# Banded attention in blocks of 127 queries with key 0 inside each key tile, and probabilities as the stationary operand

### What is the reference?

```python
mask = ((cols <= rows) & (rows - cols <= 128)) | (rows < 1) | (cols < 1)   # window 128, key 0 and query 0 global
xn = layernorm(x)                                     # x: (8, 2048, 1024)
Q, K, V = heads(xn @ Wq.T + bq), heads(xn @ Wk.T + bk), heads(xn @ Wv.T + bv)   # 16 heads of 64
attn = softmax(where(mask, Q @ K.T / 8, -1e9))
att = merge(attn @ V) @ Wo.T + bo
flat = xn.reshape(-1, 1024)
hard = one_hot(argmax(flat @ W_router + router_bias), 2)     # one of two experts per token
shared = silu(flat @ Sg) * (flat @ Su) @ Sd                  # hidden size 2048
routed = the chosen expert's silu(flat @ Wg) * (flat @ Wu) @ Wd, weighted
return x + att + routed + shared
```

### What was edited?

A step has now two tiles of keys at a distance of 127. Queries are taken in blocks of 127 (and one of 15) behind query 0, so there are 17 tiles. Each query block sees its own tile (128 keys, `Kp` and `V` at 127 times the block) and the tile before, a copy (`KA`, `VA`) of 127 keys whose row 127 is key 0. The matmuls for key 0 alone are gone. A score matmul has 128 columns. In PV the masked probabilities are the stationary operand and V with one column of ones for each head (65 columns) is streamed, so numerators and sums come out with queries on partitions; VectorE takes the reciprocals of the sums and multiplies, TensorE transposes two blocks, ScalarE copies the result into `aTh`. GpSimd makes the key copies. V goes from PSUM through three staging tiles to DRAM, and from there into both layouts; these stores are GpSimd's, the loads SyncE's.

```diff
+    own = (p <= j + 1).astype(np.float32)
+    back = np.where(p == 127, 1.0, p >= j).astype(np.float32)
+    back0 = np.where(p == 0, 0.0, back).astype(np.float32)
+    first = np.concatenate([own, back0, own, back], axis=1)
+    rest = np.concatenate([own, back, own, back], axis=1)
...
+    V = part(hTr, 16384, [NB, 1040])
+    VA_AT = [(0, part(hTr, 51744, [6, 1040])), (6, part(hTr, 0, [7, 1040])), (13, part(e3, 0, [3, 1040]))]
+    vst = [part(e0, 4096 + 1040 * i, [8, 65]) for i in range(3)]
...
+    KA = [part(e3, 8192, [16, 128]), part(e1, 4096, [16, 128])]
...
-            elif key[0] == "e":
-                it, c = key[1:]
-                lo = 256 if c == 0 else 0
-                pe.wait_ge(k0_vec.sem, k0_vec.at("k", it))
-                pe.wait_ge(fill_vec.sem, fill_vec.at("q", it, c))
-                mm = pe.matmul(bank[:, lo:512], K0z[it % 2][:], Qp[it % 2][:, 512 * c + lo:512 * (c + 1)],
...
+        def k_own(it, kt, rows):
+            if kt == NB - 1:
+                return K16[it % 2][rows, :]
+            return Kp[it % 2][rows, QB * kt:QB * kt + 128]
+
+        def queries(it, b, rows):
+            n = 15 if b == NB - 1 else 128
+            return Qp[it % 2][rows, QB * b + 1:QB * b + 1 + n]
...
             if G == 0:
                 pe.wait_ge(v_vec.sem, v_vec.at(NT - 1))
             else:
                 pe.wait_ge(exp_act.sem, exp_act.at(2 * G - 1))
-            if s % 2 == 0:
-                pe.wait_ge(fill_vec.sem, fill_vec.at("k", it, s // 2))
-                if s == 0:
-                    pe.wait_ge(fill_vec.sem, fill_vec.at("q", it, 0))
-            elif s < 7:
-                pe.wait_ge(fill_vec.sem, fill_vec.at("q", it, s // 2 + 1))
-            for kt in (2 * s, 2 * s + 1):
-                n = 256 if kt < 15 else 128
+            pe.wait_ge(fill_vec.sem, fill_vec.at("k", it, k_chunk(QB * (2 * s + 2))))
+            pe.wait_ge(fill_vec.sem, fill_vec.at("q", it, k_chunk(QB * (2 * s + 3) + 1)))
+            if s == 0:
+                pe.wait_ge(ka_pool.sem, ka_pool.at("first", it))
+            elif s == 4:
+                pe.wait_ge(ka_pool.sem, ka_pool.at("second", it))
+            elif s == 7:
+                pe.wait_ge(ka_pool.sem, ka_pool.at("own", it))
+            for u in range(4 if s < 7 else 5):
+                kt, b = 2 * s + u // 2, 2 * s + (u + 1) // 2
+                lo = 128 * u if u < 4 else 399
+                n = 15 if b == NB - 1 else 128
                 for hh in range(2):
                     rows = slice(64 * hh, 64 * hh + 64)
-                    mm = pe.matmul(pb[hh][:, 256 * (kt % 2):256 * (kt % 2) + n], Kp[it % 2][rows, 128 * kt:128 * (kt + 1)],
-                                   Qp[it % 2][rows, 128 * kt:128 * kt + n], start=True, stop=True)
+                    k = KA[it % 2][rows, kt, :] if u % 2 else k_own(it, kt, rows)
+                    mm = pe.matmul(pb[hh][:, lo:lo + n], k, queries(it, b, rows), start=True, stop=True)
             mm.then_inc(sc_mm.sem, sc_mm.tick(G))
...
         def pv(G):
             it, s = divmod(G, 8)
             P = [pt[(2 * G + hh) % NPT] for hh in range(2)]
 
-            def stationary(kt, hh):
-                return V[:, kt, 192 * it + 64 * hh:192 * it + 64 * hh + 128]
-
+            def part_of(u):
+                kt, b = 2 * s + u // 2, 2 * s + (u + 1) // 2
+                lo = 128 * u if u < 4 else 399
+                n = 15 if b == NB - 1 else 128
+                c, slot = (8 * it + b // 2, b % 2) if b < NB - 1 else (8 * it + 7, 2)
+                rows = VA(kt) if u % 2 else V[:, kt, :]
+                for hh in range(2):
+                    first = hh == 0 and ((s == 0 and u == 0) or (u == 3 and s < 7))
+                    mm = pe.matmul(chunk_bank(c)[0:n, 130 * slot + 65 * hh:130 * slot + 65 * hh + 65],
+                                   P[hh][:, lo:lo + n], rows[:, 130 * it + 65 * hh:130 * it + 65 * hh + 65],
+                                   start=first, stop=False, skip_group_check=True)
+                return mm
+
+            ih = it // 4
             if G == 0:
                 pe.wait_ge(rt_vec.sem, rt_vec.at("dhl"))
-                pe.wait_ge(set_pool.sem, set_pool.at("V"))
-            if G == 8 * 4:
-                pe.wait_ge(fill_vec.sem, fill_vec.at("v", NT - 1))
+            if G % 32 == 0:
+                pe.wait_ge(vk_in[ih].sem, 48)
+            if it % 4 == 0 and s % 2 == 0:
+                g = s // 2
+                pe.wait_ge(vb_in[ih][g].sem, 32 if g == 3 else 16)
+                pe.wait_ge(va_in[ih][g].sem, 32 if g in (1, 3) else 16)
             if s == 0 and G >= 3:
-                pe.wait_ge(nrm_vec.sem, nrm_vec.at(G - 3))
+                pe.wait_ge(at_act.sem, at_act.at(G - 3))
             pe.wait_ge(msk_vec.sem, msk_vec.at(2 * G))
             pe.wait_ge(msk_pool.sem, msk_pool.at(2 * G + 1))
-            for hh in range(2):
-                pe.matmul(chunk_bank(G)[:, 256 * hh:256 * hh + 256], stationary(2 * s, hh), P[hh][:, 0:256],
-                          start=(s == 0 and hh == 0), stop=False, skip_group_check=True)
-            for hh in range(2):
-                mm = pe.matmul(chunk_bank(G)[:, 256 * hh + 128:256 * hh + 256], stationary(2 * s + 1, hh),
-                               P[hh][:, 256:384], start=False, stop=(s == 0), skip_group_check=True)
-            if s >= 1:
-                if s == 1:
-                    pe.wait_ge(v0_in[it // 4].sem, 32)
-                    pe.wait_ge(fill_act.sem, fill_act.at("e", it, 0))
-                elif s % 2 == 0:
-                    pe.wait_ge(fill_act.sem, fill_act.at("e", it, s // 2))
-                for hh in range(2):
-                    mm = pe.matmul(chunk_bank(G)[:, 256 * hh:256 * hh + 256], V0[:, it, hh, :],
-                                   E0[it % 2][:, 256 * s:256 * (s + 1)],
-                                   start=False, stop=True, skip_group_check=True)
+            part_of(0)
+            part_of(1)
+            mm = part_of(2)
+            if s == 7:
+                part_of(3)
+                mm = part_of(4)
             mm.then_inc(pv_mm.sem, pv_mm.tick(G))
             if s < 7:
                 if G >= 2:
-                    pe.wait_ge(nrm_vec.sem, nrm_vec.at(G - 2))
-                for hh in range(2):
-                    pe.matmul(chunk_bank(G + 1)[:, 256 * hh:256 * hh + 128], stationary(2 * s + 1, hh),
-                              P[hh][:, 384:512], start=(hh == 0), stop=False, skip_group_check=True)
+                    pe.wait_ge(at_act.sem, at_act.at(G - 2))
+                part_of(3)
+
+        def turn(c):
+            pe.wait_ge(nrm_vec.sem, nrm_vec.at(c))
+            bank = chunk_bank(c).bitcast(BF16)
+            for slot in range(2):
+                mm = pe.transpose(bank[:, 128 * slot:128 * slot + 128], aN[c % 2][:, slot, :], ident[:])
+            if c % 8 == 7:
+                mm = pe.transpose(bank[:, 256:271], aN[c % 2][0:15, 2, :], ident[0:15, 0:15])
+            mm.then_inc(at_mm.sem, at_mm.tick(c))
...
         for G in range(NDS):
             scores(G)
+            if G >= 2:
+                turn(G - 2)
             for key, i, last in STEPS[G][0]:
                 fill(key, i, last)
             if G >= 1:
                 pv(G - 1)
             for key, i, last in STEPS[G][1]:
                 fill(key, i, last)
+        turn(NDS - 2)
...
         def v_evac(nt, ih, bank):
-            return v.tensor_tensor(v_dst(nt, ih).rearrange("p a (b c) -> p a b c", b=3)[:, :, 0:3:2, :],
-                                   bank.rearrange("p (a b c) -> p a b c", a=4, b=2),
-                                   bvb[:, 512 * ih:512 * (ih + 1)].rearrange("p (a b c) -> p a b c", a=4, b=2),
-                                   ALU.add)
+            return v.tensor_tensor(vst[vk(nt, ih) % 3][:, :, 0:64], bank.rearrange("p (a b) -> p a b", a=8),
+                                   bvb[:, 512 * ih:512 * (ih + 1)].rearrange("p (a b) -> p a b", a=8), ALU.add)
+
+        def v_free(nt, ih):
+            k = vk(nt, ih)
+            if k == 0:
+                v.wait_ge(set_pool.sem, set_pool.at("vst"))
+            if k >= 3:
+                before = k - 3
+                v.wait_ge(v_out[before % 3].sem, 16 * (before // 3 + 1))
...
         def normalize(c):
-            it, cc = divmod(c, 8)
-            bank = chunk_bank(c)
-            R = rec[c % 2]
-            v.wait_ge(den_act.sem, den_act.at("rec", c))
-            if c == 0:
-                v.wait_ge(xn_out[0].sem, 64)
-                v.wait_ge(xn_out[1].sem, 64)
-            v.tensor_mul(aTh[it // 4][0:64, it % 4, 256 * cc:256 * (cc + 1)], bank[0:64, 0:256], R[0:64, :])
-            v.tensor_mul(aTh[it // 4][64:128, it % 4, 256 * cc:256 * (cc + 1)], bank[64:128, 256:512], R[64:128, :]).then_inc(
-                nrm_vec.sem, nrm_vec.tick(c))
+            v.wait_ge(pv_mm.sem, pv_mm.at(c))
+            if c >= 2:
+                v.wait_ge(at_mm.sem, at_mm.at(c - 2))
```

(246 more changed lines are left out.)

83 lines of the change are left out of this document (32 added, 51 removed).

### What did one profiled run look like?

The page is one execution under the profiler, slowest core; times in us unless marked ns, Lnnn a source line. Parts: engine busy times, 40 slices in busy tenths (PEclk is TensorE's granted clock), DMA queues, the critical chain, the costliest instruction groups (busy, mean ns, idle before and its releaser), DMA issues.

```text
span 1065.7 us, 19362 instructions; the slowest of 8 cores (1050.9 to 1065.7 us)
## 1 busy us (share of the span) xinstructions
PE 1016.9 (95%) x6843; PEld 587.1 (55%) x6843; DVE 449.3 (42%) x859; ACT 408.6 (38%) x706; POOL 276.1 (26%) x292
## 2 busy tenths in 40 slices
PE   3899999999999999999999999999999999998995
PEld 1454454445554444444444444688999989743442
DVE  3756676688742221221111111345555555523331
ACT  4656666688841111111011200033233332643652
POOL 2133335554310000010234422120000000156662
PEclk9999999999999999999999999999999999998998
DMA  8692112133029832210344455144655534196441
GB/s 247 175 215 54 21 22 21 18 45 61 2 54 163 140 60 41 40 21 1 90 137 148 139 126 152 60 82 117 120 104 100 101 76 80 16 174 208 147 139 50
DMA packets 33964, 100.30 MB, mean 94 GB/s; under 512 B 7504, under 2 KB 7632, under 8 KB 31184
## 3 DMA queue, kind: packets, MB, share of 16 engines
q0 software_dynamic: 16384, 66.38, 31.9%
q1 hardware_dynamic: 17200, 32.15, 10.1%
q10 hardware_dynamic: 288, 0.52, 0.2%
HBM read 124.20 MB, written 21.53 MB: 137 GB/s over the span
## 4 chain that ended last, share of the span: by engine, by line
PE 91%; DVE 3%; issue 2%; ACT 2%; DMA 1%; SPq 0%; ACTq 0%; another core or an unknown queue 0%; POOL 0%; DVEq 0%; POOLq 0%
PE pb L588 11%; PE pb L578 11%; PE pb L610 11%; PE pb L511 10%; PE pb L547 10%; PE pb L357 10%; PE pb L522 9%; PE pb L544 5%; PE pb L363 3%; PE pb L412 2%; PE pb L331 2%; DMA hT<-x 1%; PE pb L433 1%; PE pb L369 1%; PE pb L445 1%
## 5 line engine op out<-in xcount | busy, mean ns | idle before, releaser
L1093 ACT ACTIVATE hT<-pb 128x256 bf16<-128x256 f32 x135 | 50.2, 372 | 214.1 <-PE pb L578 205.4
L357 PE MATMUL pb<-xr,e 128*128 128x512 bf16 x512 | 129.9, 380 | 1.7 <-DVE e L705 1.7
L588 PE MATMUL pb<-xr,e 128*128 128x256 bf16 (+1 forms) x1008 | 128.9, 268 | 2.2 <-issue 2.2
L578 PE MATMUL pb<-xr,e 128*128 128x256 bf16 (+1 forms) x1008 | 128.5, 268 | 1.1 <-issue 1.1
L511 PE MATMUL pb<-xr,gur 128*128 128x512 bf16 x512 | 119.8, 379 | 0.5 <-DVE e L740 0.5
L610 PE MATMUL pb<-xr,hT 128*128 128x512 bf16 x480 | 111.7, 386 | 5.7 <-ACT xr L1087 4.4
L547 PE MATMUL pb<-e,hT 128*128 128x512 bf16 x512 | 115.7, 379 | 0.0
L522 PE MATMUL pb<-xr,gur 128*128 128x512 bf16 x448 | 105.8, 379 | 0.0
L1142 POOL TENSOR_TENSOR misc<-misc 128x512 bf16<-128x512 bf16 x64 | 73.5, 1149 | 124.0 <-ACT misc L1040 123.7
L1061 ACT ACTIVATE hT<-pb 128x512 bf16<-128x512 f32 x64 | 38.1, 597 | 167.9 <-PE pb L511 167.9
L885 DVE TENSOR_TENSOR hT<-hT,pb 128x512 bf16<-128x512 bf16 x56 | 38.5, 688 | 151.3 <-PE pb L522 151.2
(11 more groups left out here) (168 smaller groups left out, 1279.9 us busy)
## 6 DMA issues: line engine op xcount, KB each, us to landing
e<-GUr POOLq DMA_DIRECT2D x16, 1024.0 KB, 10.3
gur<-GUs POOLq DMA_DIRECT2D x16, 512.0 KB, 7.6
misc<-x SPq DMA_DIRECT2D x32, 256.0 KB, 3.2
z<-misc SPq DMA_DIRECT2D x32, 256.0 KB
hT<-x SPq DMA_DIRECT2D x10, 512.0 KB, 7.1
e<-Wqk POOLq DMA_DIRECT2D x8, 512.0 KB, 8.1
e<-Ds POOLq DMA_DIRECT2D x2, 2048.0 KB, 22.2
e<-Dr POOLq DMA_DIRECT2D x8, 512.0 KB, 12.1
```

Of the source, the lines that this page charges most:

```text
L357: mm = pe.matmul(bank[:], wqk[it % 2][:, 0 if kind == "q" else 1, i, :], xnT[:, i, 512 * n:512 * (n + 1)], start=(i == 0), stop=(i == 7))
L578: mm = pe.matmul(pb[GB[n % 4]][:, 0:width], wts[:, 0, td, :], xs(td, cols.start, cols.stop), start=(td == 0), stop=(td == 7))
L588: mm = pe.matmul(pb[UB[n % 4]][:, 0:width], wts[:, 1, td, :], xs(td, cols.start, cols.stop), start=(td == 0), stop=(td == 7))
```

### What were the times without the change?

| | |
|---|---|
| time, median of 3 runs | 1070.18 us (1065.63 to 1074.63) |
| the profiled execution's own time | 1067.54 us |
| its span, slowest of 8 cores | 1065.7 us (1050.9 to 1065.7) |
| busy: TensorE, its weight loads | 1016.9 us (95%), 587.1 us (55%) |
| busy: VectorE, ScalarE, GpSimd | 449.3, 408.6, 276.1 us |
| granted TensorE clock, the 8 cores | 0.989 to 0.994 |

### Did it help?

Change in run time: +10.9%.

| | before | after |
|---|---|---|
| median of 10 runs | 1068.11 us | 1185.43 us |
| ratio | 1 | 1.109 (95% interval 1.105 to 1.112) |
| span of core 2 in the profiled run | 1060.8 us | 1190.4 us |
| its first score matmul | 79.65 us | 101.25 us |
| from there to the first gate matmul | 217.2 us | 318.6 us |

Of the 129.6 us between the two spans, 21.6 lie ahead of the attention stage, 101.4 in it and 6.6 behind it. Core 2 is read throughout; after the change it is, with core 1, the slowest.

The account below looks back on a forecast made before the run. The prediction took TensorE to bound the attention stage. From 1070 us it took 23 us of gain and added 6 us (3 for transpose waits, 3 for V through DRAM and key copies), giving 1053 us, range 1042 to 1069.

Parts of the forecast that it names:

- V now goes through DRAM ahead of the stage, and GpSimd stores V and copies keys between its masks: 3 us.: Ahead of and in the attention stage: V's way through DRAM and GpSimd's stores and key copies were allowed 3 us.
- The gain is 0.36 us a step.: TensorE, attention stage: 0.76 us removed per step of two key tiles, 0.40 added; gain 23 us over 64 steps.
- The new parts: TensorE, per step: eight 65-column PV matmuls 0.24 us, two transposes 0.11, scores in twice the matmuls 0.05 more than 0.32.
- the 0.66 us charged for each: TensorE, removed PV work per step: three PV parts 0.55 us, the part for the next chunk about 0.11 more.
- the assumed latency of 0.16: Estimated 0.16 us, taken off the times for eight load-and-matmul pairs, giving 25 ns at 2 columns and 56 at 128.
- The transposes wait for VectorE's reciprocal and product ...; I allow 3 us.: TensorE, attention stage: transposes wait for VectorE's work, which follows PV by half a step; allowed 3 us.
- The strongest way to slower: Attention stage: key copies, V stores and late transposes make TensorE wait 0.55 us every step, 35 us, ending at 1082 us.

### Why was the prediction wrong?

**The time.** 1053 us was forecast, faster by 1.6%; the measured ratio is 1.109, some 1187 us on the forecast's scale of 1070, outside the range of 1042 to 1069.

**The main cause: the twelve loads that bring V's second layout back from DRAM have 127 rows, and a load of 127 rows runs on one of the 16 DMA engines.** SyncE's next issue stood behind them for 22.3 us at four tiles and 11.4 at two, some 5.6 us for every 127 rows (24 GB/s), and longer with other transfers under way; where nothing else ran the DMA share was 0.07. This held back the last x tiles (26.8 us in one issue; VectorE waited 18.9 us for one of them, and the stage began 21.6 us late) and then V itself, for which PV waited 86.8 us. With the same loads cut into 112 and 15 rows and nothing else changed the ratio fell from 1.109 to 1.015, and PV's wait to 10.9 us. The kernel before, given loads of 113 and 127 rows of x, lost 22 us, while one of 126 rows held nobody up.

The Trainium skill, "DMA: Bandwidth & Descriptors", section "Why a DMA increments its semaphore by 16 and not by 1", states that a DMA runs on the largest number of engines up to 16 that divides the slowest dimension of both its access patterns, and names 127 partitions as one that gets a single engine, for DMAs issued from SyncE the lowest-numbered. The runs agree: 127 and 113 rows show one engine's share (0.06 to 0.07), 113 and 127 rows queued behind each other, and 112 + 15 rows went fast; which engine it was no run shows.

**"V now goes through DRAM ahead of the stage, and GpSimd stores V and copies keys between its masks: 3 us."** This step failed. It charged the stores and key copies some GpSimd time and looked neither at how a load of 127 rows is spread nor at what stands behind it in its queue. Nor is all of it ahead of the stage: the half for heads 8 to 15 falls inside, and the fifth head pair, the first to need it, took 65.7 us instead of 23.5. A kernel that neither stores nor loads V, and whose PV reads ones in its place, gives the price: the way through DRAM cost 314.4 - 204.6 = 110 us of the stage (first to last score matmul, with and without it) and 21 us ahead of it (first score matmul at 101.25 and 80.18 us). Of the 110 us in the stage 88 went with the cut into 112 and 15 rows. The other 22 us stayed: PV still waited 10.9 us for V at the first pair, where the DMA engines were full (share 1.03 from 80 to 100 us, in the kernel before 0.26); VectorE stood up to 6.7 us for a free staging tile, and the transposes waited for VectorE behind that (5.0 us in one step). How the 22 us divide among these was not separated. The key copies, which the kernel without the way through DRAM still has, cost little: TensorE waited 1.3 us for GpSimd's masks there.

**"The gain is 0.36 us a step."** The mechanism was right, the size off. An undisturbed head pair, the seventh, went from 23.3 to 21.4 us in the kernel after itself: 0.24 us a step, which would be 15 us over 64 steps. The new parts cost what was said: in a step with nothing to wait for the 8 score matmuls took 0.33 us, the two transposes 0.12, the 8 PV matmuls 0.25. Such a step took 2.52 us, against 2.7 to 3.0 before. What the sum left out are the pair's ends: with the 17th block of 15 queries the steps in which a pair ends and the next begins took 2.79, 2.76 and (with one filler matmul more) 2.93 us, and before, the first and last step of a pair had fewer PV matmuls than the 0.66 us charged for each. A slip without weight: eight matmuls of 2 columns, 0.34 us less the assumed latency of 0.16, are 22 ns each and not the 25 of the prediction; but sixteen of them took 0.40 us, and that is 25.

**"The transposes wait for VectorE's reciprocal and product ...; I allow 3 us."** The wait was foreseen, its size not: without the way through DRAM they waited 7.4 us, in five places. Gain and waits together gave 8.6 us in the stage and a ratio of 0.989 (0.984 to 0.994).

**The strongest way to slower**, 1082 us by key copies, V stores and late transposes that make TensorE wait 0.55 us in every step, did not name V's loads, and spread a wait over all steps. The sixth and seventh head pairs (22.2 and 21.4 us, before 23.3) show hardly any; the loss sits mainly in two places, where each half of V is first needed (88.1 and 65.7 us for the first and fifth pair, which took 29.7 and 23.5).

**Also part of the loss, not separated by a run:** TensorE's clock. With TensorE idle from 118 to 130 us the granted clock was 0.50, the lower of its two levels (1.2 of 2.4 GHz), and after a wait matmuls ran slow at first: six projection matmuls took 2.74 us right after a wait of 4.2 us, and six microseconds later 1.46. For the matmuls of the stage TensorE was busy 215.0 us, and 195.9 in the kernel without the way through DRAM, whose trace has 34 fewer of some 1,980 records: 15 to 19 us of the loss, an estimate. The mean clock of the core was 0.930, before 0.990; with the loads cut 0.982. In the profiled run it also stood at 0.81 in the last 38 us of work, though TensorE was busy throughout; 0.19 of 38 us, an estimate of 7, is as much as the 6.6 us lost behind the stage. That this comes from the change was not tested.

### What carries over to other kernels?

A tile size chosen for the matmuls is paid again wherever its rows lead a DMA: before choosing 127, ask how each load of 127 rows is spread, and cut it (here 112 and 15 rows gave back 88 us of the stage). A slow DMA costs twice, once for its data and once for all that stands behind it in the same queue. A saving of columns on TensorE is worth its rows only if the data still arrive; TensorE had no slack in the stage (busy for 50.00 of 50 us before), so the late loads showed in its time.

### What did the runs show of the hardware?

- A SyncE load of 127 or 113 rows with nothing beside it moved 23 to 26 GB/s at a DMA share of 0.06 to 0.07; one of 126 rows kept nobody waiting, and behind 112 + 15 rows of V, where 26.8 us had stood, the next issue took 0.8 us (up to 9.5 elsewhere, with the DMA engines full).
- Two such loads did not run side by side: 127 rows issued 14.4 us after 113 rows arrived 29.3 us after them.
- Such a load holds up SyncE itself: behind it the next issue took up to 26.8 us, so transfers that have nothing to do with it were not even queued.
- A matmul of 65 columns with its own 128 x 128 weights took 31 ns in a row of eight (0.25 us), between 25 ns for 2 columns (sixteen in 0.40 us) and 55 to 60 for 128 (two in 0.11 to 0.12 us).
